# Moving the first cross-attention projections into the last two slots of the delta stage

## The diff under test

Rows, adapter keys and queries of batch 0 are made inside delta slots 31 and 32. On TensorE they stand between the steps of the solve, the projections cut in halves; the results are taken by ScalarE and VectorE within the same slots. The tiles x_b, ctx_b, raw and keys are shared by both stages and overlay delta tiles whose last use is over. The first context load moves ahead of the four weight loads, and the query and key weights get semaphores of their own. The cross stage starts with keys and values; the queries are rotated from the start. Its first square root comes ahead of ScalarE's other work, and a mask load waits for the guard of the mask before.

```diff
+            def ahead_of_cross(what, first=True, last=True):
+                n = EARLY.index(what)
+                bank = early_bank(what)
+                if n == 0:
+                    pe.wait_ge(gate_ready, 2 * DOUBLES)
+                    pe.wait_ge(ln_made_rows, 4)
+                elif first and n > 1:
+                    pe.wait_ge(early_act, n - 1)
+                if what in ("x0", "x1"):
+                    for k in range(KC):
+                        mm = pe.transpose(bank[:, k * P:(k + 1) * P], tokens[:, n, k * P:(k + 1) * P], ident)
+                else:
+                    if what == "ak0" and first:
+                        pe.wait_ge(weights_loaded[1], 16)
+                        pe.wait_ge(ctx_ready, 16)
+                    if what == "q0" and first:
+                        pe.wait_ge(weights_loaded[0], 16)
+                    weight, source = (cross_weights[1], ctx_b) if what[0] == "a" else (cross_weights[0], x_b)
+                    for h in [h for h in range(2) if (first, last)[h]]:
+                        m = 2 * (n % 2) + h
+                        for k in range(KC):
+                            mm = pe.matmul(bank[:, h * S:(h + 1) * S], weight[:, k, m * P:(m + 1) * P], source[:, k, :],
+                                           start=(k == 0), stop=(k == KC - 1))
+                if last:
+                    mm.then_inc(early_made, 1)
...
             if post:
                 post_w0()
+            if w == DOUBLES - 1:
+                ahead_of_cross("x0")
+            if w == DOUBLES:
+                ahead_of_cross("q1", True, False)
...
             if post:
                 post_carry()
+            if w == DOUBLES - 1:
+                ahead_of_cross("x1")
+            if w == DOUBLES:
+                ahead_of_cross("q1", False, True)
...
             if solve:
                 g_step(1)
+            if w == DOUBLES - 1:
+                ahead_of_cross("ak0", True, False)
...
             if post:
                 post_w1()
+            if w == DOUBLES - 1:
+                ahead_of_cross("ak0", False, True)
...
             if solve:
                 f_step(3)
+            if w == DOUBLES - 1:
+                ahead_of_cross("ak1", True, False)
...
             if solve:
                 g_step(3)
+            if w == DOUBLES - 1:
+                ahead_of_cross("ak1", False, True)
...
             if solve:
                 f_step(4)
+            if w == DOUBLES - 1:
+                ahead_of_cross("q0", True, False)
...
             if solve:
                 g_step(4)
+            if w == DOUBLES - 1:
+                ahead_of_cross("q0", False, True)
...
-        PROJECT = ("x0", "x1", "q0", "q1", "ak0", "ak1", "k0", "k1", "v0", "v1", "av0", "av1")
+        DONE = {(what, 0) for what in ("x0", "x1", "q0", "q1", "ak0", "ak1")}
+        PROJECT = ("k0", "k1", "v0", "v1", "av0", "av1")
...
+            turn_back(dve, "q0", 0)
+            turn_back(dve, "q1", 0)
             for use in order[:len(PROJECT)]:
                 dve_take(dve, use)
...
                     if b:
                         wait(sp, made, made_at["av1", b - 1])
-                    sp.dma_start(ctx_b[:], ctx_dram[:, :, b * S:(b + 1) * S]).then_inc(ctx_loaded, 16)
+                        sp.dma_start(ctx_b, ctx_dram[:, :, b * S:(b + 1) * S]).then_inc(ctx_loaded, 16)
                     if b > 1:
                         wait(sp, topped, 4 * HALVES * (b - 1))
+                    wait(sp, mask_guarded, b)
                     sp.dma_start(mask[:, b % 2], mask_dram[b]).then_inc(mask_loaded, 16)
```

More of the change, by code:

```diff
@@ L59, with delta_phase @@
 SPAN = 2 * P + P + 1
-def delta_phase(nc, sem_stack, tokens, x_t, ident, sources, alpha_dram, ahead):
+def delta_phase(nc, sem_stack, tokens, x_t, ident, sources, alpha_dram, ahead, room, first_batch):
     w_in, conv_w, w_out = sources["w_in"], sources["conv_w"], sources["w_out"]
@@ L66, in delta_phase @@
         a = Space(nc, stack, "dr_", sem_stack)
-        w_g = a.sb("w_g", [P, KC, 6, P])
+        x_b, ctx_b, raw, keys, cross_weights, weights_loaded, first_ctx = first_batch
+        w_g = room[0][:, 0:KC * 6 * P].rearrange("p (k m n) -> p k m n", k=KC, m=6)
+        acc = room[0][:, KC * 6 * P:KC * 6 * P + 4 * S].rearrange("p (a b n) -> p a b n", a=2, b=2)
+        qk_sq = room[1][:, 0:4 * S].rearrange("p (a b n) -> p a b n", a=2, b=2)
+        v_t = room[1][:, 4 * S:8 * S].rearrange("p (a b n) -> p a b n", a=VH, b=2)
+        alpha = room[2][:, :].rearrange("p (a n) -> p a n", a=2)
         taps = a.sb("taps", [P, GH, 4, TAPS])
@@ L79, in delta_phase @@
         eps = a.sb("eps", [P, 1])
-        alpha = a.sb("alpha", [P, 2, VH * SPAN])
         decay = a.sb("decay", [P, 2, VH * SPAN])
         dec_gam = a.sb("dec_gam", [P, 2, VH, NC, P])
-        acc = a.sb("acc", [P, 2, 2, S])
         qk = a.sb("qk", [P, 2, 2, 2, S])
-        qk_sq = a.sb("qk_sq", [P, 2, 2, S])
-        v_t = a.sb("v_t", [P, VH, 2, S])
         gate = a.sb("gate", [P, 2, 2, VH, S])
@@ L163, in delta_phase, with early_bank @@
         o_turned, gated_made, y_done, y_added = sem("o_turned"), sem("gated_made"), sem("y_done"), sem("y_added")
+        early_made, early_act, early_dve, ctx_ready = (sem(n) for n in ("early_made", "early_act", "early_dve", "ctx_ready"))
+        EARLY = ("x0", "x1", "ak0", "ak1", "q0", "q1")
+        def early_bank(what):
+            return bank_p[EARLY.index(what) % 2]
         WINDOW = 4 * P
@@ L509, in measure, with take_early @@
                 act.activation(ln_den[:, n, :], moments[:, n, :, 1], ACT.Sqrt, bias=ln_eps[:, 0:1]).then_inc(ln_rooted, 1)
+            def take_early(what):
+                n = EARLY.index(what)
+                bank = early_bank(what)
+                act.wait_ge(early_made, n + 1)
+                if what[0] == "x":
+                    op = act.activation(x_b[:, :, n * P:(n + 1) * P], bank[:].rearrange("p (k n) -> p k n", k=KC), ACT.Copy)
+                else:
+                    m = n % 2
+                    op = act.activation(keys[:, 0, 2 * m:2 * m + 2, 1, :], bank[:].rearrange("p (m n) -> p m n", m=2), ACT.Copy)
+                op.then_inc(early_act, 1)
             if w < 0:
@@ L557, in act_slot @@
                 op.then_inc(u0_made, 1)
+            if w == DOUBLES - 1:
+                take_early("x0")
+                take_early("x1")
             if project:
@@ L569, in act_slot @@
                 op.then_inc(u1_made, 1)
+            if w == DOUBLES - 1:
+                take_early("ak0")
             if project:
@@ L585, in act_slot @@
                 op.then_inc(o_squared, 1)
+            if w == DOUBLES - 1:
+                take_early("ak1")
             if project:
@@ L729, in normalise, with take_early @@
                     v.tensor_scalar(at, at, moments[:, n, t, 0:1], ln_den[:, n, t:t + 1], ALU.subtract, ALU.mult).then_inc(ln_made_rows, 1)
+            def take_early(what):
+                n = EARLY.index(what)
+                m = n % 2
+                v.wait_ge(early_made, n + 1)
+                v.transpose(raw[:, 2 * m:2 * m + 2, :].rearrange("p t n -> p (t n)"), early_bank(what)[:, :]).then_inc(early_dve, 1)
             if w < 0:
@@ L785, in dve_slot @@
                 average(finished)
+            if w == DOUBLES:
+                take_early("q1")
             if solve:
@@ L828, in dve_slot @@
                         .then_inc(gated_made, 1)
+            if w == DOUBLES - 1:
+                take_early("q0")
             if finished >= 0:
@@ L918, in _ @@
                         sp.dma_start(wo_g[:], w_out[w // PAIRS_B]).then_inc(w_out_loaded, 16)
+                sp.wait_ge(summed, 4 * DOUBLES)
+                sp.dma_start(ctx_b, first_ctx).then_inc(ctx_ready, 16)
                 sp.wait_ge(projected, 6 * DOUBLES)
-                for to, source in ahead[1]:
-                    sp.dma_start(to, source).then_inc(ahead[2], 16)
+                for to, source, done in ahead[1]:
+                    sp.dma_start(to, source).then_inc(done, 16)
             @block.tensor
@@ L939, in _ @@
                 v.wait_ge(ln_made_rows, 4 * (PAIRS_B - 1))
+                v.wait_ge(early_dve, 2)
             @block.gpsimd
@@ L967, with cross_phase @@
 LOWEST_F32 = -3.4028234663852886e38
-def cross_phase(nc, sem_stack, used, tokens, ctx_dram, mask_dram, weights, tables, tables_loaded, ident, chosen_rows, choice_sources):
+def cross_phase(nc, sem_stack, used, shared, tokens, ctx_dram, mask_dram, weights, tables, tables_loaded, ident, chosen_rows, choice_sources):
     pick, labels, counts = chosen_rows
@@ L978, in cross_phase @@
         zeros = a.sb("zeros", [P, S])
-        x_b = a.sb("x_b", [P, KC, S])
-        ctx_b = a.sb("ctx_b", [P, KC, S])
+        x_b, ctx_b, raw, keys, weights_loaded = shared
         mask = a.sb("mask", [P, 2, QT, S])
-        raw = a.sb("raw", [P, XT, S])
         by_sin = a.sb("by_sin", [P, 2, 2, S])
         q_pair = a.sb("q_pair", [P, 2, XT, 2, S])
```

(42 more changed lines are left out.)

## The computation

```python
x = _layernorm(x + _L0_attn_ref(x, ...))          # gated delta rule, 8 q/k heads, 16 v heads of 128
x = _layernorm(x + _L0_xattn_ref(x, mask, ctx, Wq, Wk, Wv, Wo, gate))   # 32 heads of 16
x = _layernorm(x + _L0_ffn_ref(x, ...))           # router picks 32 of 256 tokens per batch

# in _L0_xattn_ref, hidden_states = x and adapter = ctx
q = split_heads(hidden_states @ Wq)
k = split_heads(hidden_states @ Wk)
v = split_heads(hidden_states @ Wv)
q = q * cos + _rotate_half(q) * sin
k = k * cos + _rotate_half(k) * sin
w = softmax(q k^T * inv_sqrt_d + attention_mask)
a_k, a_v = split_heads(adapter @ Wk), split_heads(adapter @ Wv)
a_w = tanh(gate) * softmax(q a_k^T * inv_sqrt_d)
return join_heads(w @ v + a_w @ a_v) @ Wo
```

## Where the time went without the edit

| what | value |
|---|---|
| time, median of 3 runs | 2846.16 us (2842.46 to 2847.46) |
| profiled execution, and its span | 2846.07 us, 2844.3 us |
| TensorE matmul busy in the span | 2714.4 us (95%) |
| VectorE, ScalarE, GpSimd busy | 1863.5, 1288.8, 475.9 us |
| 1610 to 1640 us (end of slot 31): TensorE busy, granted clock | 22.86 us, 0.71 |
| 1640 to 1660 us (slot 32): TensorE busy, granted clock | 15.68 us, 0.75 |
| 1660 to 1702 us (head of the cross stage): TensorE, GpSimd busy, granted clock | 38.55 us, 25.20 us, 0.99 |

### Its profile

One profiled execution on the slowest core, in us unless ns is written; L12 is line 12 of the kernel. 1 busy time (PEld: TensorE's weight loads), 2 busy tenths in 40 slices (PEclk: granted clock), 3 DMA queues, 4 the chain that ended last, 5 costly groups with the idle time before them and its releaser, 6 DMA issues. The chain is left out here.

```text
span 2844.3 us, 80636 instructions
## 1 busy us (share of the span) xinstructions
PE 2714.4 (95%) x34134; PEld 1681.2 (59%) x34134; DVE 1863.5 (66%) x5175; ACT 1288.8 (45%) x3137; POOL 475.9 (17%) x626
## 2 busy tenths in 40 slices
PE   7999999999999999999999889999999999976998
PEld 3565555656555565555556556666666666653466
DVE  5565655656556565665656537888888988886633
ACT  3343333334334343343334226676766767763231
POOL 1111111111111111111111131122131221200020
PEclk9999999999999999999999889999999999998999
DMA  5010110100101101101101100000000000001341
GB/s 190 20 44 5 31 46 20 34 26 21 43 17 32 35 14 31 35 13 31 46 4 30 61 31 1 13 9 6 13 2 13 13 2 13 2 2 69 138 185 67
DMA packets 96774, 99.95 MB, mean 35 GB/s; under 512 B 38176, under 2 KB 84384, under 8 KB 95264
## 3 DMA queue, kind: packets, MB, share of 16 engines
q1 hardware_dynamic: 96256, 94.27, 10.3%
q0 software_dynamic: 160, 0.52, 0.0%
HBM read 89.93 MB, written 4.85 MB: 33 GB/s over the span
## 5 line engine op out<-in xcount | busy, mean ns | idle before, releaser
L200 PE MATMUL dr_p<-x_t,dr_w_g 128*128 128x512 f32 x1536 | 746.8, 613 | 11.1 <-DMA dr_w_g<-in_w_in 7.7
L1246 ACT ACTIVATE xa_probs<-xa_probs,xa_low 128x256 f32<-128x256 f32 x1024 | 430.2, 497 | 17.9 <-DVE xa_low L1413 13.3
L200 PEld LDWEIGHTS dr_p<-x_t,dr_w_g 128*128 128x128 f32 x1536 | 267.1, 192 | 229.2 <-issue 219.3
L1178 PEld LDWEIGHTS xa_t<-ident,xa_probs 128*128 128x128 f32 x2048 | 224.3, 141 | 159.2 <-ACT xa_probs L1246 97.9
L1178 PE MATMUL xa_t<-ident,xa_probs 128*128 128x128 f32 x2048 | 285.5, 280 | 21.8 <-ACT xa_probs_t L1252 15.5
L624 DVE SCALAR_TENSOR_TENSOR dr_acc<-dr_p,dr_taps,dr_acc 128x510 f32<-128x510 f32 (+2 forms) x384 | 285.1, 743 | 24.3 <-ACT dr_acc L487 16.3
L1413 DVE CUSTOM_DVE_ANT_0 xa_probs<-xa_s,xa_mask 128x256 f32<-128x256 f32 x512 | 209.7, 410 | 77.7 <-PE xa_s L1165 77.4
L1252 ACT ACTIVATE xa_probs_t<-xa_t 128x512 f32<-128x512 f32 x256 | 152.6, 596 | 229.8 <-PE xa_t L1178 229.7
L1413 DVE CUSTOM_DVE_ANT_0 xa_probs<-xa_s,xa_zeros 128x256 f32<-128x256 f32 x512 | 214.9, 420 | 0.1
L1422 DVE COPY xa_probs_t<-xa_t 128x512 f32<-128x512 f32 x256 | 176.4, 689 | 41.0 <-PE xa_t L1178 29.8
L487 ACT ACTIVATE dr_acc<-dr_p,dr_taps 128x512 f32<-128x512 f32 x128 | 87.5, 683 | 236.0 <-PE dr_p L200 236.0
(11 more groups left out here) (302 smaller groups left out, 4645.1 us busy)
## 6 DMA issues: line engine op xcount, KB each, us to landing
dr_alpha<-alpha_rows SPq DMA_DIRECT2D x64, 254.0 KB, 4.1
dr_w_g<-in_w_in SPq DMA_DIRECT2D x48, 256.0 KB, 5.9
dr_alpha<-alpha_rows SPq DMA_DIRECT2D x32, 256.0 KB, 5.4
ff_wide<-in_fw_qkv SPq DMA_DIRECT2D x8, 1024.0 KB, 15.4
x_t<-in_x_t SPq DMA_DIRECT2D x4, 1024.0 KB, 7.3
tokens<-in_x_tok SPq DMA_DIRECT2D x1, 4096.0 KB, 16.3
dr_wo_g<-in_w_out SPq DMA_DIRECT2D x8, 512.0 KB, 3.8
xa_ctx_b<-in_ctx_t SPq DMA_DIRECT2D x8, 512.0 KB, 3.9
```

Of the source, the lines that this page charges most:

```text
L200: mm = pe.matmul(bank[:, :], w_g[:, k, m, :], x_t[:, k, 2 * S * batch:2 * S * (batch + 1)], start=(k == 0), stop=(k == KC - 1))
L1178: mm = pe.transpose(bank_t[i % 2][:, at:at + P], probs[:, v % 3, i, kind, kt * P:(kt + 1) * P], ident)
L1246: op = act.activation(at, at, ACT.Exp, bias=low[:, v % 3, i, kind:kind + 1], scale=-1.0)
```

## Expected

It took the kernel as bound by TensorE, busy 95% of the span, though not where the change acts. Head -8, slots +1.5, clock +2 us sum to -4.5 us, predicting 2841.5 us, 8 times in 10 between 2834 and 2849 us.

## Measured

The edit hardly moved the run time (-0.28%).

The changed kernel takes 2837.19 us (median of 13 runs, 2832.98 to 2841.4) against 2845.36 us for the kernel before (13 runs, 2839.32 to 2851.98): a ratio of 0.9972, with a 95% interval of 0.9965 to 0.998, or about 8 us less. The profiled execution took 2835.69 us; its span is 2833.9 us.

The account below looks back on a forecast made before the run.

Parts of the forecast that it names:

- The chain behind the head: Head of the cross stage: key rotation on GpSimd becomes the last wait, so not all 16 us are gained.
- The size of that gain: Head of the cross stage: about 8 us gained, with GpSimd's chain starting only about 1.7 us earlier.
- The slots: Last two delta slots: 7 and 1 us longer chain, 5 to 7 us back at full clock, net +1.5 us.
- The slower side that was feared: Both slots: clock stays low, an inserted half projection takes 3.6 us, slots grow 15 us, time about 2853 us.
- The clock behind the new wait: Before the first scores: TensorE's new idle may lower the clock there, +2 us.
- The sum: Whole kernel: -8 us, +1.5 us and +2 us make -4.5 us.
- The outcome held likeliest: Whole kernel: time within 0.2% of before, chance 0.46; faster by over 0.2% had 0.42, slower 0.12.

## Looking back

### Why the prediction was nearly right, and which terms were off

The main cause of the outcome: taking 16 us of rows, queries and adapter keys out of TensorE's head of the cross stage shortened that head by 9.2 us (37.30 to 28.06 us), and putting them between the steps of the last two delta slots cost nothing (70.4 us before, 70.4 us after); 1.5 us were lost again to a low clock behind a new wait. That is 7.7 us in the traces and 8.2 us in the medians (2845.36 to 2837.19 us, ratio 0.9972, 0.9965 to 0.998).

- **The chain behind the head: right.** The forecast was that half of the 16 us would be lost because GpSimd's rotation of queries and keys becomes the last wait. TensorE now waits 7.18 us for the transposes behind that chain. With GpSimd's guard of the mask moved from ahead of the rotation to behind it, the head shrank by another 2.3 us.
- **The size of that gain: a little too small.** The sum had 8 us, the traces show 9.2 us. The term that was mis-sized is that the chain would start "only about 1.7 us earlier" (its two parts, a wait of 1.26 us that goes and a mask load issued 0.55 us sooner, make 1.8 us). Counted from the first TensorE work of the cross stage GpSimd's rotation starts 3.4 us earlier (4.23 us and not 7.64 us). The load was issued 0.6 us sooner and the wait went, as forecast; what the sum left out is that the load also lands sooner, 2.6 us after its issue and not 4.1 us. The context load no longer stands just ahead of it. The traces go with that reason: the mask landed after 3.9 to 4.1 us in the four traced kernels, the one before among them, that load the context just ahead of it, and after 2.6 to 2.7 us in the four, the changed one among them, that do not; the order of the two loads was not tried by itself. Against this, the chain itself, from the rotation to the end of the key transposes, took 23.7 us and not 23.2 us.
- **The slots: mechanism right, price too high.** The forecast was 8 us of lengthening (7 us in slot 31, 1 us in slot 32) less 5 to 7 us from a higher clock, which makes 1 to 3 us; it was entered as +1.5 us. Measured is net zero: +5.67 us up to the f step of slot 31 that begins to join blocks of 32 rows, ahead of which all the pieces of that slot stand, and -5.69 us behind it, with the two pieces of slot 32 in it, for which the forecast makes -4 to -6 us. So the mis-sized term is the lengthening of slot 31, with 7 us where 5.67 us came; the clock rose in that stretch too, from 0.86 to 0.95, and the trace does not part the two. In the kernel before, the granted clock was 0.67 at the end of slot 31 and 0.76 in slot 32; after, it is 1.00 and 0.93, and four output matmul records take 1.98 us instead of 3.58 us. That the clock does this was shown without the rest of the change: 13.9 us of matmuls that nobody reads, added to the kernel before where TensorE waited, made its slots 6.0 us shorter (ratio 0.9978, 0.9967 to 0.9989), and 16 us of them at the change's own places left the slots at 70.6 us and the time unchanged (0.9993, 0.9982 to 1.0003).
- **The slower side that was feared did not come:** it had the clock staying low in the slots and 3.6 us for each half projection, for about 2853 us. Half projections take 1.9 to 2.0 us. In the changed kernel a time of this size came only with the moved work in one block at the end of slot 32: 2854.57 us, slots 86.3 us, clock 0.76 in slot 31. So the gain hangs on the interleaving.
- **The clock behind the new wait: right, slightly high.** The forecast was +2 us, the traces show +1.5 us. The first group of scores takes 2.09 us instead of 1.14 us; with unread matmuls in the wait it took 1.14 us again, and the stretch to the third group 13.2 us instead of 15.9 us.
- **The sum** was -4.5 us and came out at -7.7 us: 1.2 us more from the head, 1.5 us from the slots, 0.5 us from the clock behind the wait. The three errors went the same way, so none hid another. The time lies inside the forecast range. The outcome held likeliest, within 0.2% (0.46), was missed by a little: 0.28% was gained, to which the forecast gave 0.42.

TensorE: Matmul & The Clock Gate of the Trainium skill, in Part 1, says that the throttled state is the default and that activity releases it. The traces agree: added unread work took the granted clock of the end of slot 31 from 0.67 to 1.00.

### What to carry to other kernels

Work that can be moved ahead is best put between the steps of a chain in which TensorE waits for other engines and runs at its low clock: here part of it went into the waits, and what it lengthened came back from the clock; the same work in one block behind the chain cost its full 16 us. Keep each piece near the length of the wait: pieces of 1.9 us in waits of 0.6 to 1.1 us came out even, pieces of 3.6 us cost 12.7 us. Before counting on the stretch that work is taken from, add up the next engine's chain there: it kept 7 of 16 us here, and moving one 1.5 us operation, with its 1 us wait for a load, out of its front shortened the head by another 2.3 us.

### What the runs showed of the hardware that was not expected

- A kernel became faster by doing more: 13.9 us of unread matmuls made it 0.22% faster (ratio 0.9978, 0.9967 to 0.9989).
- Here a wait cost more than its own length. After 7.2 us without work the granted clock over the next 15.9 us was 0.62. In the kernel before, with no such wait, it also fell there, to 0.76, as the score pipeline filled.
- VectorE's normalisation of the last token tiles (tensor_scalar, 128x512) was slower beside GpSimd. In the kernel before it took 540 to 546 ns for each tile in the delta stage; in the head of the cross stage the two tiles that started before GpSimd's guard of the mask took 541 and 547 ns, and the two beside it 831 and 971 ns. In the head of the changed kernel, beside GpSimd's guard and rotation, all four took 943 to 1491 ns. The first rotation took 1.58 us there and 1.41 us before. The normalisation was off the path; the rotation is on it. GPSIMD Engine Reference of the Trainium skill, section 1, Specifications, says that GpSimd shares its SBUF interfaces with VectorE, and that there is contention with VectorE instructions in a two-port mode or with two SBUF inputs. The longer times beside each other agree with contention, though no run here separated the two engines, and no trace shows the mode.
